# A fused decoder layer on one core: tiles of the second sequence interleaved with tiles of the first, keys and values of 12 tiles held

**Profile.** One profiled execution on the slowest core, in us unless ns is written; L12 is line 12 of the kernel. 1 busy time (PEld: TensorE's weight loads), 2 busy tenths in 40 slices (PEclk: granted clock), 3 DMA queues, 4 the chain that ended last, 5 costly groups with the idle time before them and its releaser, 6 DMA issues.

```text
span 983.9 us, 14761 instructions
## 1 busy us (share of the span) xinstructions
PE 904.5 (92%) x4604; PEld 694.3 (71%) x4604; DVE 617.0 (63%) x1447; ACT 562.3 (57%) x1112; POOL 223.8 (23%) x239
## 2 busy tenths in 40 slices
PE   6699898999999897999989899999878599999996
PEld 5467676777777675776766677777667488888885
DVE  4666758667859677678676678787677533233321
ACT  2487767677867676668667577676534122222221
POOL 4112421302212121222213143112210322322221
PEclk9799999999999999899999999999978899999999
DMA  8910000020000000000000001400222100000000
GB/s 279 296 43 1 1 1 1 1 86 1 1 1 1 1 1 1 1 1 1 1 1 1 6 12 57 143 1 1 86 86 90 55 22 22 25 27 27 27 17 9
DMA packets 23338, 35.36 MB, mean 36 GB/s; under 512 B 1920, under 2 KB 19201, under 8 KB 23265
## 3 DMA queue, kind: packets, MB, share of 16 engines
q1 hardware_dynamic: 20256, 26.54, 8.8%
q0 software_dynamic: 2592, 6.71, 2.1%
q10 hardware_dynamic: 416, 1.18, 0.3%
HBM read 21.41 MB, written 13.41 MB: 35 GB/s over the span
## 4 chain that ended last, share of the span: by engine, by line
PE 51%; DVE 7%; issue 5%; ACT 2%; POOL 1%; DVEq 0%; ACTq 0%; POOLq 0%
PE W L1518 7%; PE S L1495 5%; PE O L1495 5%; PE W L1407 3%; PE O L1316 3%; PE O L1313 3%; PE S L1298 3%; PE O L1314 3%; PE S L1297 3%; PE W L1449 2%; PE W L1375 2%; PE W L1429 2%; PE S L1332 1%; PE W L1437 1%; PE W L1421 1%
## 5 line engine op out<-in xcount | busy, mean ns | idle before, releaser
L1043 DVE TENSOR_TENSOR pl<-pr,ph 128x512 fp32r<-128x512 f32 x288 | 200.4, 698 | 69.5 <-ACT pr L806 62.6
L805 ACT ACTIVATE ph<-S 128x512 fp32r<-128x512 f32 x288 | 173.8, 603 | 107.5 <-PE S L1298 104.9
L806 ACT ACTIVATE pr<-S 128x512 f32<-128x512 f32 x288 | 172.9, 600 | 0.0
L1313 PE MATMUL O<-ph,vhi 128*65 128x512 f32 x288 | 144.5, 502 | 0.0
L1316 PE MATMUL O<-pl,vhi 128*65 128x512 f32 x288 | 116.1, 403 | 10.2 <-DVE pl L1043 10.0
L1298 PE MATMUL S<-qT,kT 128*128 128x512 f32 x288 | 115.4, 401 | 0.0
L1314 PE MATMUL O<-ph,vlo 128*65 128x512 f32 x288 | 114.8, 398 | 0.0
L1297 PE MATMUL S<-qT,kT 128*128 128x512 f32 x288 | 114.2, 397 | 0.0
L677 POOL TENSOR_TENSOR rs<-ri,half 128x1 f32<-128x1 f32 x48 | 36.0, 751 | 279.8 <-DVE ri L939 279.8
L914 ACT ACTIVATE gate<-S 128x512 f32<-128x512 f32 x38 | 20.6, 596 | 101.1 <-PE S L1495 101.1
L700 POOL TENSOR_TENSOR rn<-ssc,half 128x17 f32<-128x17 f32 x16 | 54.6, 3411 | 95.9 <-DVE ssc L1074 95.7
(11 more groups left out here) (179 smaller groups left out, 1714.2 us busy)
## 6 DMA issues: line engine op xcount, KB each, us to landing
sorted_rows<-pad_row SPq DMA_DIRECT2D x8, 1028.0 KB, 14.5
raw<-in_w_v SPq DMA_DIRECT2D x16, 512.0 KB, 4.4
wps<-in_w_proj SPq DMA_DIRECT2D x4, 1024.0 KB, 9.4
wqkv<-in_wqkv_t ACTq DMA_DIRECT2D x1, 1152.0 KB, 6.7
wout<-in_wout_t SPq DMA_DIRECT2D x1, 1024.0 KB, 10.0
xall<-in_x SPq DMA_DIRECT2D x1, 1024.0 KB, 10.8
xall<-in_x SPq DMA_DIRECT2D x1, 768.0 KB, 8.1
wrb<-in_wr_t SPq DMA_DIRECT2D x1, 512.0 KB, 8.5
```

The lines of the kernel that those rows point to most:

```text
L805: nc.scalar.activation(ph[:, k % RING, :], S[k % AHEAD][:], ACT.Exp, scale=SIM_SCALE).then_inc(ph_ready, 1)
L806: nc.scalar.activation(pr[:, k % RING, :], S[k % AHEAD][:], ACT.Exp, scale=SIM_SCALE)\
L1043: nc.vector.tensor_tensor(pl[:, k % RING, :], pr[:, k % RING, :], ph[:, k % RING, :].bitcast(F32), ALU.subtract).then_inc(pl_ready, 1)
L1313: nc.tensor.matmul(o, vhi[:, vs, 0:DH + 1], ph[:, k % RING, :], start=j == 0, stop=False)
```

**Old kernel.**

| what | value |
|---|---|
| runs, median (lowest to highest) | 984.73 us (984.34 to 988.41) |
| span of the profiled execution | 983.9 us |
| TensorE busy | 904.5 us, 92% of the span |
| VectorE busy | 617.0 us, 63% |
| ScalarE busy | 562.3 us, 57% |
| GpSimd busy | 223.8 us, 23% |
| chain that ended last | PE 51%, DVE 7%, issue 5%, ACT 2%, POOL 1% |

**Task.**

```python
x = x + attn(layernorm(x), g1, Wq, Wkv, Wout, g2)      # causal: row i sees keys 0..i of its sequence
x = x + xattn(layernorm(x), ctx, ctx, ...)             # 16 heads, 77 keys
x = x + ffn(layernorm(x), w_router, w_v, w_proj)       # argmax of 4 experts, each 256 -> 2*1024 -> 256

# in attn
q = l2norm(q * 16) * 4;  k = l2norm(k) * 4             # q: 16 heads of 64, k and v: one head of 64
sim = einsum('bhid,bjd->bhij', q, k)                   # masked above the diagonal
out = layernorm(einsum('bhij,bjd->bhid', softmax(sim), v).reshape(b, n, 1024) @ Wout.T) * g2
```

**Modification.** An order of tiles is given, and everything that was indexed by tile is indexed by place in that order where it concerns the schedule, and by `ORDER[t]` where it concerns the data. The first five places are tiles 0 to 4, then tiles 8, 9, 10 and 11 of the second sequence alternate with 5, 6 and 7 of the first; the last four places are as before. The ring of keys and values grows from 10 tiles to 12, an unused gap in SBUF shrinks by as much, and the statistics of tiles 8 to 15 are computed one slot earlier. Lines that only put `ORDER[t]` for `t` in an index of `xall`, `mv` or `rstd` are left out but for one.

```diff
-KV = TPB + 2
+KV = TPB + 4
+ORDER = [0, 1, 2, 3, 4, 8, 5, 9, 6, 10, 7, 11, 12, 13, 14, 15]
...
-        ("stats", 1, -2, 7, 0), ("blocks", 0, -1, 7, 0), ("stats", 2, 3, 3, 0), ("blocks", 0, 4, 3, 1)]
+        ("stats", 1, -2, 7, 0), ("blocks", 0, -1, 7, 0), ("stats", 2, 2, 3, 0), ("blocks", 0, 4, 3, 1)]
...
-            steps += [(t, g, j) for j in range(t % TPB + 1)]
+            steps += [(t, g, j) for j in range(ORDER[t] % TPB + 1)]
...
-        gap = sb(early, "gap", [P, 1416])
+        gap = sb(early, "gap", [P, 640])
...
-            return steps[k][2] == steps[k][0] % TPB
+            return steps[k][2] == ORDER[steps[k][0]] % TPB
+
+        def key_slot(t, j):
+
+            return ORDER.index(ORDER[t] - ORDER[t] % TPB + j) % KV
+
+        def keys_unread(t):
+
+            return group_start[GROUPS * (ORDER.index(ORDER[t - KV] // TPB * TPB + TPB - 1) + 1)]
...
                         if t >= KV:
-                            pool.wait_ge(pv_done, group_start[GROUPS * TPB * ((t - KV) // TPB + 1)])
+                            pool.wait_ge(pv_done, keys_unread(t))
...
                         if t >= KV:
-                            act.wait_ge(s_ready, group_start[GROUPS * TPB * ((t - KV) // TPB + 1)])
+                            act.wait_ge(s_ready, keys_unread(t))
...
-                        nc.vector.tensor_scalar(z[t % 2][:], xall[:, t, 0:DIM], mv[:, t, 0:1], rstd[:, t:t + 1],
+                        nc.vector.tensor_scalar(z[t % 2][:], xall[:, ORDER[t], 0:DIM], mv[:, ORDER[t], 0:1], rstd[:, ORDER[t]:ORDER[t] + 1],
...
-                ks = (t - t % TPB + j) % KV
+                ks = key_slot(t, j)
...
-                vs = (t - t % TPB + j) % KV
-                last = j == t % TPB
+                vs = key_slot(t, j)
+                last = j == ORDER[t] % TPB
...
-                    b = t // TPB
+                    b = ORDER[t] // TPB if t < TILES else 0
```

More of the change, by code:

```diff
@@ L683, in scatter @@
                 pool.indirect_dma_start(out=sorted_rows, out_offset=bass.IndirectOffsetOnAxis(ap=pos_i[:, t:t + 1], axis=0),
-                                        in_=xall[:, t, :], in_offset=None).then_inc(scattered, 16)
+                                        in_=xall[:, ORDER[t], :], in_offset=None).then_inc(scattered, 16)
             for k, stages in program("pool"):
@@ L718, in _ @@
                         pool.wait_ge(xa_step, t + 1)
-                        nc.gpsimd.tensor_tensor(xall[:, t, 0:DIM], xall[:, t, 0:DIM], xa[:], ALU.add)\
+                        nc.gpsimd.tensor_tensor(xall[:, ORDER[t], 0:DIM], xall[:, ORDER[t], 0:DIM], xa[:], ALU.add)\
                             .then_inc(x1_ready, 1)
@@ L724, in _ @@
                         pool.wait_ge(z2_ready, t + 1)
-                        nc.gpsimd.tensor_tensor(xall[:, t, 0:DIM], xall[:, t, 0:DIM], boutb[:], ALU.add)\
+                        nc.gpsimd.tensor_tensor(xall[:, ORDER[t], 0:DIM], xall[:, ORDER[t], 0:DIM], boutb[:], ALU.add)\
                             .then_inc(x1b_ready, 1)
@@ L1057, in _ @@
                     elif name == "norm_x":
-                        dve.wait_ge(rstd_ok, 1 + sum(t >= hi for _, hi in X_PARTS))
+                        dve.wait_ge(rstd_ok, 1 + sum(ORDER[t] >= hi for _, hi in X_PARTS))
                         if t >= 2:
                             dve.wait_ge(side_ready, job_count("z_turn", 0, t - 2))
-                        nc.vector.tensor_scalar(z[t % 2][:], xall[:, t, 0:DIM], mv[:, t, 0:1], rstd[:, t:t + 1],
+                        nc.vector.tensor_scalar(z[t % 2][:], xall[:, ORDER[t], 0:DIM], mv[:, ORDER[t], 0:1], rstd[:, ORDER[t]:ORDER[t] + 1],
                                                 ALU.subtract, ALU.mult).then_inc(z_ready, 1)
@@ L1128, in _ @@
                         dve.wait_ge(x1_ready, t + 1)
-                        root_of(1, t, xall[:, t, 0:DIM])
+                        root_of(1, t, xall[:, ORDER[t], 0:DIM])
                     elif name == "z2_norm":
@@ L1132, in _ @@
                             dve.wait_ge(side_ready, job_count("z2_turn", 0, t - 1))
-                        normed(1, t, z2[:], xall[:, t, 0:DIM]).then_inc(z2_ready, 1)
+                        normed(1, t, z2[:], xall[:, ORDER[t], 0:DIM]).then_inc(z2_ready, 1)
                     elif name == "scores":
@@ L1167, in _ @@
                         dve.wait_ge(x1b_ready, t + 1)
-                        nc.vector.tensor_tensor(xall[:, t, 0:DIM], xall[:, t, 0:DIM], W[job % WB][:, 0:DIM], ALU.add)\
+                        nc.vector.tensor_tensor(xall[:, ORDER[t], 0:DIM], xall[:, ORDER[t], 0:DIM], W[job % WB][:, 0:DIM], ALU.add)\
                             .then_inc(dve_freed, 1)
@@ L1171, in _ @@
                         dve.sem_inc(x2_ready, 1)
-                        root_of(2, t, xall[:, t, 0:DIM])
+                        root_of(2, t, xall[:, ORDER[t], 0:DIM])
                     elif name == "weights_low":
@@ L1179, in _ @@
                     elif name == "x2_norm":
-                        normed(2, t, z3[:], xall[:, t, 0:DIM]).then_inc(z3_ready, 1)
+                        normed(2, t, z3[:], xall[:, ORDER[t], 0:DIM]).then_inc(z3_ready, 1)
                     elif name == "logits":
```

**Predicted.** TensorE was taken to bound the stretch where the change acts; of about 9 us there (5.9 idle, about 3 low clock) a third to a half was given back, a gain of 5 to 6 us: 979 us, range 969 to 989.

**Effect.** The edit saved 1.3% of the run time.

| what | before | after |
|---|---|---|
| median, first comparison | 984.54 us | 973.49 us (970.52 to 974.7, 4 runs) |
| ratio, first comparison | | 0.9867, 95% interval 0.9843 to 0.9892 |
| ratio in a later comparison, 6 runs more | | 0.9892, 95% interval 0.9856 to 0.9927 |
| span of the profiled execution | 983.9 us | 972.8 us |
| first to last attention step | 659.0 us | 655.1 us |

What follows compares the result with a forecast made beforehand.

Steps and rivals of the forecast that it cites:

- The tail was taken to be as it was: From 700 us on, behind the attention: forecast as unchanged, with no gain counted there.
- A gain of 5 to 6 us within the attention: Net forecast: about 9 us to be had around the middle of the attention, less a third to a half given back.
- That this gain would come from the middle, where three short tiles follow each other: 75 us around mid-attention, tiles with one to three key blocks: 5.9 us TensorE idleness plus about 3 us of low clock.
- waits for VectorE that were read as those of short tiles: TensorE waits of 2.5, 1.6, 1.4 and 1.1 us, ascribed to three short tiles carrying their side work back to back.
- A long tile's steps cover a short tile's chain: Each short tile would stand between tiles of 20 to 32 steps, whose steps cover its side work.
- A third to a half given back in new squeezes: Long tiles prepared within a short one's 8 positions, value transposes in the 4-step slot: a third to half of 9 us lost.
- The longer ring loosens nothing that costs: Ring of keys and values: its lengthening only loosens waits that no row shows as costly.
- The matmuls are the same ones: Attention steps: 288 either way, same tiles and shapes, so nothing is removed from TensorE's 904.5 us.
- The way to the other side: Three isolated short slots each cost a 2.5 us-like wait, plus one 0.86-clock window: about 11 us, 990 us; slower 0.18.

**Why the prediction had the direction and half of the size.**

Some words first. A place is a position in the order of tiles. A tile's chain is its side work after its own last attention step: projection, cross attention, router. The tail is the stage from the last attention step to the first feed-forward matmul. "At equal clock" is by a fit over 164 executions of all kernels: the mean granted clock varies from run to run, and the time with it, by 5.2 us for each 0.01.

The main cause: bringing the short tiles of the second sequence forward moved their chains ahead of the long tiles at the end. In places 5 to 11 TensorE then has 67 matmul records more, in places 12 to 15 it has 51 fewer, and in the tail 16 fewer. The last four places took 198.0 us and not 213.1, the tail 75.0 us and not 82.1, against 12.5 us more in places 5 to 11. With the new order but the chains of tiles 13 and 14 held at their old positions the kernel took 0.9952 of the time before, some 5 us less; with these chains free as well 0.9867, 11 us less.

- **The tail was taken to be as it was. This step failed.** The time from the last attention step to the first feed-forward matmul was 82.1 us before and 75.0 us after, so 7 of the 11 us lay where the sum had a zero. The tail is not fixed: it holds whatever the chains of the last tiles have not yet done, 365 matmul records before and 349 after, at a granted clock of 0.83 and 0.86. The last tile's chain ended 56.2 us behind the last step before and 49.1 us after; what follows took 25.9 us in both. With the two chains put back the tail was 83.8 us again, and the kernel 7.2 us slower in the mean (3.9 us at equal clock). I had read the tail as a stage of its own, and not asked what of the attention's side work runs in it.
- **A gain of 5 to 6 us within the attention: the size held, by luck.** With the tail held as it was, the new order gave 0.9952 (0.993 to 0.9975), or 5.1 us at equal clock. That is the forecast size, but it came from another place than the forecast had it, as the next point shows, so the working behind it was not sound.
- **That this gain would come from the middle, where three short tiles follow each other: wrong.** The forecast counted 5.9 us of idleness in 75 us there and about 3 us of low clock. In the same 75 us TensorE is idle for 5.8 us after the change. In the seven tiles of places 5 to 11 TensorE was idle for 13.4 us before and 14.3 us after, with 6.8 us at the lower level of the clock (1.2 of 2.4 GHz) before and 10.2 us after. The idleness fell in places 12 to 15, from 7.4 to 2.8 us, and the half-clock time there from 3.4 us to none (13.7 us in another profile of the old plan). Of the waits for VectorE that were read as those of short tiles (2.5, 1.6, 1.4 and 1.1 us) the last three lay in those last places.
- **A long tile's steps cover a short tile's chain: not what mattered.** With tiles 8, 9 and 10 back to back but early the kernel took 970.91 us, 0.986 of before, no worse than with the tiles alternating.
- **A third to a half given back in new squeezes: not seen as such.** Nothing was gained in the middle that could be given back there; places 5 to 11 became 12.5 us longer because they do 67 matmul records more, TensorE being busy there for 11.5 us more.
- **The longer ring loosens nothing that costs: right.** Alone it gave 1.001 (0.999 to 1.0029).
- **The matmuls are the same ones: right.** The profile has 4604 matmul records before and after. TensorE's busy time still fell, from 904.5 to 898.6 us, and with it the half-clock time of the profiled execution, from 68.8 to 58.2 us.
- **The way to the other side, an isolated short slot costs a wait of 2.5 us and a window at low clock:** the waits are there (2.6 and 2.0 us after the change, in the old middle), and so is one more half-clock stretch of 3.4 us, but they replace others of the same size.

The clock is in the sum too. The mean granted clock rose from 0.967 to 0.973, worth 2.7 us by the runs' own slope of 5.2 us for 0.01; the rest, 9.0 us, stands at equal clock. The clock alone doesn't explain the tail: with idle matmuls (their result is never read) added to the old tail its clock rose from 0.83 to 0.89, more than with the change (0.86), and yet it took 79.7 us, 2.4 less and not 7.1.

Two things keep the explanation from being "less work in the tail" alone. Putting the chains of tiles 13 and 14 forward in the old order shortened the tail by 9.3 us, but lengthened the last four tiles by 5.6 us, and at equal clock gained nothing; letting the last four chains go as early as they could in the new order shifted 6.2 us from the tail into the last tiles. The order makes room in the last tiles. It is not the only way to a gain: with only the statistics of tiles 8 to 15 computed one slot earlier, in the old order, the tail fell by 4.5 us and the last four places by 1.3 us, and the kernel was 3.2 us faster at equal clock (1.6 to 4.8). In the new order the statistics aren't needed: with them put back the kernel took 972.17 us, 0.9862 of before.

"Perfetto Trace Analysis" of the Trainium skill, section Optimization Strategy, says that interleaving stages with different limits may help. The runs here show no gain from interleaving as such: with the short tiles early but back to back the kernel took 970.91 us. Nor is it clear that the limits differed, as TensorE was busy for 20.96 to 24.24 of 25 us even in the stretch of the short tiles.

What stays open: whether the alternating order has anything of its own under 1 us; why all four short tiles early (ring of 13) took 977.4 us, 1.3 us more than the changed kernel beside it, and not less; why in the old order the last four places, with the same number of matmuls, took 6.9 us more in one placing of the chains than in another; and whether the lowest ratio, 0.9844 with tiles 8, 9 and 10 early and 28 idle matmuls in the tail, is more than the 0.986 without them.

**What to carry to other kernels.**

When a kernel puts deferred work between the steps of a main loop, ask first how much of it is still undone when the loop ends, and count that tail as part of any reordering: here it held 7 of 11 us. Bring the parts with much side work and few steps forward, so that later parts have room; moving work across the end of the loop without making room was at best an even exchange here. And where a greedy plan (each piece goes to the first position that has room) places the work, change one input at a time: moving 3 us of statistics by one slot was worth 0.8% by itself, 3.2 us of it at equal clock.

**What the runs showed of the hardware that was not expected.**

The granted clock differs from execution to execution of one and the same kernel (0.962 to 0.970 over 17 executions of the kernel before in one comparison), and with it the time, by 5.2 us for each 0.01. That is half of what the lost clock would be if TensorE set the pace everywhere: 0.01 of 984 us is 9.8 us. In the last four tiles, where TensorE is nearly always busy, one and the same plan took 213.1 us with 3.4 us at half clock and 217.5 us with 13.7, so there 10.3 us more at half clock went with 4.4 us more. So a difference of 3 us between two kernels can be clock alone. Keeping TensorE busy with idle matmuls did raise the clock of the tail from 0.83 to 0.89 and won 2.4 us of it in one kernel. In another, with all four short tiles early, the clock of the tail stayed at 0.88 and the tail became 1.5 us longer.
